# Linear attention and a top-2 mixture of experts on 8 cores: ranks written in order, two summed sets of squares, a shorter reciprocal root, and another order of late work

## The chip, the cores and the metric

The kernel runs as one program on the 8 cores of one Trainium2 chip. Each core owns one sequence of the batch (1024 tokens of 256 values) and, for the routing, looks at all 8192 tokens. The metric is the device time in microseconds of the slowest core; lower is better.

## The reference, cut to what matters

```python
xn  = layernorm(x)                        # x: 8 x 1024 x 256
# attention: 16 heads, S = sigmoid(decay) * S + k (x) v,  o = q . S, over the 1024 tokens in order
att = (o * rsqrt(mean(o * o) + 1e-6) * norm_weight) @ o_w.T
# feed-forward on all 8192 tokens
scores  = softmax(xn @ w_gate.T)                       # 8 experts
s       = (scores + expert_bias).reshape(N, 4, 2)
keep    = top-2 of the 4 groups, by the sum of a group's two scores
picks   = top-2 experts within the kept groups
routed  = rows sorted by pick, silu(r @ w1[e]) * (r @ w3[e]) @ w2[e]
shared  = silu(xn @ sw1.T) * (xn @ sw3.T) @ sw2.T
out     = shared.at[flat_idx].add(routed)
y       = x + att + ffn
```

The scattered index is the expert's number (0 to 7), as the reference has it, and so the routed outputs land in the first eight tokens. Each core therefore works out one routed row besides its own 1024 tokens. For that it needs, of all 8192 tokens, who picked which expert and the place of each pick in the order of experts (a count over all tokens).

## The kernel before, in words

The queues of the five engines are written out by hand, each in program order, with semaphores between them. Nothing is planned at run time: an instruction that waits holds all that is behind it on its engine.

**Own tokens.** Four parts of 256 tokens are normalised and transposed (lines 859, 347, 383), scanned (line 501), and multiplied by the up weights (`up_part`, line 868), gated (`silu`, line 360; `gate_mul`, line 507) and multiplied by the down weights (`d_part`) and by the output weights (`o_part`, both line 925). ScalarE drains the first three parts of both (`drain_o` line 423, `drain_d` line 428), VectorE adds them to x (`add_o_parts` line 511, `add_d_parts` line 516) and takes the fourth from PSUM itself (lines 523 and 531). SyncE then stores four parts (line 278), the first two of them after the first `add_d_parts`.

**Routing statistics.** All tokens come transposed in seven pieces of 1024 (j = 1 to 7). ScalarE squares each piece (`squares`, line 355), in two halves of 128 features each (k = 0, 1). TensorE multiplies the piece by gate weights (`route_x`) and the squares by a column of 1/256 (`route_squares`), both line 880, each one product for each of 4 groups and 2 values of k, which the profile counts as 16 matmuls of 256 columns, as it counts two for each f32 product. The result is copied by ScalarE (`copy_logits`, line 367) and transposed back (`route_transposes`, line 918).

**Routing on VectorE** comes in two batches of 32 columns (128 x 32 tokens). `route_stats` (lines 575 to 598) makes the variance and its reciprocal root: a guess by integer arithmetic and three steps of Newton, nine dependent instructions on 32 columns. `route_scale` (line 604) scales the logits, ScalarE takes the exponential (`router_exp`, line 372), `route_scores` (from line 611) adds the bias, `route_groups` (from line 625) ranks and masks the groups, `route_ranks` (from line 667) ranks the experts and gives the picks (line 694). `own_part` (line 699) and `route_rows` (lines 705 to 711) find the place and weight of the core's own pick, and `row_parts` (lines 715, 717) splits the weight in two. A batch starts when VectorE has ended the one ahead of it. ScalarE has to load another table at each change between exponential and Silu.

**Late part.** TensorE's queue has, from line 1012: shared row products, `o_part(0)`, row products, `d_part(0)`, `o_part(1)`, the row through w1 and w3 (line 1036), `d_part(1)`, four transposes (line 1044), `o_part(2)`, the counts (line 1049, which wait for both batches' picks), the transpose of a (line 1055), the 32 small shared products into the row's output (`quarters`, line 1059, which wait for POOL's `row_en`, line 330), and `d_part(2)`. VectorE reads the counts (line 822), makes the weights of 16 columns at a time (`weights`, lines 803 to 814), TensorE transposes them (`weight_transposes`, line 1078), ScalarE or VectorE copies the result (line 462; `copy_weights`, line 819), `gather(n)` multiplies (line 1094), ScalarE applies Silu (line 469), and `reduce(n)` sums (line 1109). `gather(n)` needs the copy of transposes n // 2. `o_part(3)` and `d_part(3)` are placed as halves between these. POOL has the difference of a (line 321) ahead of the row's scale (lines 326 to 330); ScalarE writes the four blocks of a (line 456) after TensorE's transpose, and the down drain and the first copy of transposes behind that. The last instructions are the products of the routed row (line 1059 again), VectorE's addition (line 850) and SyncE's store of the row.

Of the kernel before, what the change touches and what calls it, by code (L numbers as in the profile page):

```python
# [4 lines left out]
P = 128  # L5
# [29 lines left out]
OWN_PARTS = 4  # L35
OT = NT * TT // OWN_PARTS
ROW_BUFS = 4
RSQRT_GUESS = 1597463007.0

# [9 lines left out]
def build(nc, x_t, x_own, x_row, small, w_up, w_down, w_o, w1, w2, w3, identity, consts, out_own, out_row):  # L49
# [13 lines left out]
    with ctx:  # L63
# [3 lines left out]
        def sem(name):  # L67
            return ctx.enter_context(nc.semaphore(name))
# [58 lines left out]
        silu_first = sb("silu_first", [P, 1])  # L127
# [101 lines left out]
        sq_ready = sem("sq_ready")  # L229
# [54 lines left out]
        def _(pool):  # L284
# [13 lines left out]
            def token_scale(i):  # L298
# [21 lines left out]
            pool.wait_ge(a_step, 3)  # L320
            G.tensor_tensor(a_parts[:, :, 2, :], a_f[:, :].unsqueeze(1).to_broadcast([P, 4, E]),
                            a_h[:, :].bitcast(f32).unsqueeze(1).to_broadcast([P, 4, E]), ALU.subtract)\
                .then_inc(a_step, 1)

# [7 lines left out]
                .then_inc(row_en_ready, 1)  # L332

        @block.scalar
        def _(act):
# [80 lines left out]
            router_exp(1)  # L416
# [16 lines left out]
            A.activation(silu_first[:, :], power[:, :], ACT.Silu)  # L433
# [3 lines left out]
            drain_d(0)  # L437
            drain_o(1)
# [33 lines left out]
        def _(dve):  # L472
# [72 lines left out]

            route_at = [0] * NB
# [21 lines left out]
            def route_stats(b):  # L568
# [14 lines left out]
                mark(b, V.tensor_scalar(nx, x, -0.5, None, ALU.mult))  # L583
# [6 lines left out]
                for _ in range(3):  # L590
                    mark(b, V.tensor_tensor(t, y, y, ALU.mult))
                    after(b)
                    mark(b, V.tensor_tensor(t, t, nx, ALU.mult))
                    after(b)
                    mark(b, V.scalar_tensor_tensor(y, t, 1.5, y, ALU.add, ALU.mult))
                    after(b)
                if b == 0:
                    mark(b, V.memset(tok_rstd[:, 0:OWN_TILES], 1.0))
                    after(b)
# [19 lines left out]
            def route_groups(b):  # L619
# [17 lines left out]
                mark(b, V.scalar_tensor_tensor(rk[:, :, 0:2].rearrange("p t i -> p i t"), far[:, :, :, 0], -1.0,  # L637
                                               far[:, :, :, 1], ALU.mult, ALU.subtract))
# [11 lines left out]
            def route_ranks(b):  # L650
# [51 lines left out]
            def route_rows(b):  # L702
# [4 lines left out]
                V.tensor_tensor(of(b, place), of(b, pos), of(b, own_rank), ALU.add).then_inc(row_ready, 1)  # L707
                chosen = of(b, prob)[:, :, E]
# [75 lines left out]
            own_part(0)  # L784
            route_rows(0)
# [9 lines left out]
            route_rows(1)  # L795
            row_parts(1)
# [29 lines left out]
            dve.wait_ge(row_ready, 2 * NB)  # L826
            weights(0)
            weights(1)
            dve.wait_ge(res_in, 16)
# [3 lines left out]
            add_d_parts(slice(0, 4))  # L833
# [4 lines left out]
            weights(3)  # L838
            add_d_parts(slice(4, 6))
            copy_weights(3)  # L840
# [12 lines left out]
        def _(pe):  # L853
# [54 lines left out]
            def route_squares(j, stop=False):  # L908

                a, h = j // 2, j % 2  # L910
                pe.wait_ge(sq_ready, j)
                route_products(a, [wsq[:, :]] * KC, [sq_of[a][:, k, :] for k in range(KC)], slice(h, h + 1),
# [311 lines left out]
```

## Time and profile before

| what | us |
|---|---|
| median of 3 runs | 78.51 (78.08 to 78.9) |
| the profiled execution, its device time | 78.31 |
| its span on the slowest core (core 3), first to last instruction | 76.5 |
| spans of the eight cores | 75.4 to 76.5 |
| TensorE's mean granted clock on the cores | 0.998 to 1.000 |

The span ends with the store of the row; 1.8 us of the device time lie around it. Times below are from the start of core 3's span. In rows, PE is TensorE's matmuls, PEld its weight loads, DVE VectorE, ACT ScalarE and POOL GpSimd; `pair` is a pair of PSUM banks, and `xt` also names buffers that lie in its space. A row of stretches has the stretch, its length, then the busy us and instructions of PE, PEld, DVE, ACT and POOL, the granted clock as a share of full speed, the DMA's busy share and GB/s. A row of a timeline or chain has its start and its length in us.

### The profile page before, as it was taken

How to read it: one execution, taken by the hardware profiler on the slowest of the kernel's cores; microseconds unless marked ns; L12 is line 12 of the kernel's file. 1: busy time of each engine (PE TensorE's matmuls, PEld its weight loads, DVE VectorE, ACT ScalarE, POOL GpSimd, SP SyncE). 2: the span in 40 equal slices, each digit the busy share in tenths (PEclk: the TensorE clock that was granted, in tenths of full speed). 3: DMA queues.
4: the chain of work that ended last, by engine and by line, in shares of the span. 5: the costliest groups of instructions: out<-in, count | busy, mean ns of one | idle time of the engine just before them, and what ended most of it. 6: DMA issues, size and time to landing. Idle time of an engine off the chain costs nothing.

```text
span 76.5 us, 1901 instructions; the slowest of 8 cores (75.4 to 76.5 us)
## 1 busy us (share of the span) xinstructions
PE 71.2 (93%) x744; PEld 46.1 (60%) x744; DVE 59.2 (77%) x197; ACT 47.6 (62%) x69; POOL 9.7 (13%) x30
## 2 busy tenths in 40 slices
PE   3999896999999999999999999999799999999970
PEld 3999742636553453534453887358486777767750
DVE  2076767899999588699999999999989998982210
ACT  0296655399992959949493759835546644769200
POOL 6017227400000003500000200000700000000000
PEclk9999999999999999999999999999999999999999
DMA  1899999999999899830999894000000024032100
GB/s 13 248 195 276 319 305 276 306 353 351 381 304 347 308 317 349 291 116 11 302 246 296 233 385 173 17 0 0 0 9 4 0 102 172 0 137 107 39 9 1
DMA packets 4681, 13.96 MB, mean 182 GB/s; under 512 B 568, under 2 KB 832, under 8 KB 4544
## 3 DMA queue, kind: packets, MB, share of 16 engines
q1 hardware_dynamic: 4216, 13.63, 55.9%
q10 hardware_dynamic: 456, 0.21, 1.3%
q8 instruction: 6, 0.10, 0.6%
q14 instruction: 3, 0.02, 0.1%
HBM read 12.79 MB, written 1.05 MB: 181 GB/s over the span
## 4 chain that ended last, share of the span: by engine, by line
PE 75%; DMA 10%; POOL 3%; ACT 3%; DVE 2%; SPq 2%; issue 1%; POOLq 0%; DVEq 0%
PE pair L925 18%; PE pair L880 17%; PE pair L868 16%; DMA own<-x_own 10%; PE pair L1109 6%; PE pair L1094 4%; PE pair L1078 3%; PE pair L1036 2%; PE pair L1059 2%; PE pair L948 2%; ACT xn L383 1%; PE pair L859 1%; PE pair L889 1%; PE pair L918 1%; SPq L261 1%
## 5 line engine op out<-in xcount | busy, mean ns | idle before, releaser
L868 PE MATMUL pair<-xnt,wup 128*128 128x512 f32 x32 | 15.9, 611 | 0.0
L469 ACT ACTIVATE xt<-pair 128x1024 f32<-128x1024 f32 (+1 forms) x9 | 8.1, 929 | 3.9 <-PE pair L1094 3.9
L948 PE MATMUL pair<-ones 128*128 128x128 f32 x48 | 8.5, 335 | 1.3 <-DVE ones_b L722 1.3
L948 PEld LDWEIGHTS pair<-ones 128*128 128x128 f32 x48 | 7.6, 243 | 1.5 <-DVE ones_b L722 1.3
L355 ACT ACTIVATE sq_b<-xt 128x2048 f32<-128x2048 f32 x4 | 7.6, 1908 | 1.1 <-DMA xt<-x_t 1.0
L925 PE MATMUL pair<-wdn,xn 128*128 128x256 f32 x32 | 8.1, 392 | 0.0
L925 PE MATMUL pair<-wo,e_sb 128*128 128x256 f32 x32 | 8.0, 389 | 0.0
L868 PEld LDWEIGHTS pair<-xnt,wup 128*128 128x128 f32 x32 | 5.3, 190 | 4.6 <-issue 4.3
L880 PE MATMUL pair<-xt,wgx 128*32 128x256 f32 x112 | 7.4, 382 | 0.0
L925 PEld LDWEIGHTS pair<-wdn,xn 128*128 128x128 f32 x32 | 5.7, 189 | 1.7 <-issue 0.8
L925 PEld LDWEIGHTS pair<-wo,e_sb 128*128 128x128 f32 x32 | 5.7, 190 | 1.1 <-ACT xt L423 0.2
L355 ACT ACTIVATE sq<-xt 128x2048 f32<-128x2048 f32 x3 | 5.7, 1909 | 0.8 <-DMA xt<-x_t 0.8
L486 DVE BATCH_NORM_STATS2 stats<-own 128x6 f32<-128x256 f32 x8 | 3.0, 418 | 3.7 <-DMA own<-x_own 3.7
L880 PEld LDWEIGHTS pair<-xt,wgx 128*32 128x32 f32 x112 | 3.3, 109 | 3.4 <-issue 1.5
L1109 PE MATMUL pair<-xt,ws 128*32 128x128 f32 x128 | 4.9, 278 | 0.0
L383 ACT ACTIVATE xn<-own,shift,rstd 128x256 f32<-128x256 f32 x5 | 2.9, 597 | 2.9 <-POOL shift L305 2.9
L880 PE MATMUL pair<-sq_b,wsq 128*32 128x256 f32 x64 | 4.2, 380 | 0.0
L1094 PE MATMUL pair<-a_blk,ws_tr_sb 64*128 64x256 f32 x32 | 3.7, 322 | 0.0
L1109 PEld LDWEIGHTS pair<-xt,ws 128*32 128x32 f32 x128 | 3.1, 109 | 1.1 <-issue 0.3
L859 PE MATMUL pair<-ident,xn 128*128 128x128 f32 x16 | 2.5, 281 | 1.2 <-ACT xn L383 1.2
L317 POOL TENSOR_TENSOR rms<-rms,power 128x8 f32<-128x8 f32 x1 | 1.6, 1633 | 15.7 <-DVE rms L543 15.7
L428 ACT ACTIVATE xt<-pair 128x512 f32<-128x512 f32 x3 | 1.8, 598 | 2.9 <-PE pair L925 2.9
(182 smaller groups left out, 127.6 us busy)
## 6 DMA issues: line engine op xcount, KB each, us to landing
xt<-x_t SPq DMA_DIRECT2D x7, 1024.0 KB, 17.7
xt<-w SPq DMA_DIRECT2D x4, 512.0 KB, 8.2
own<-x_own SPq DMA_DIRECT2D x4, 256.0 KB, 5.8
sq<-w SPq DMA_DIRECT2D x1, 1024.0 KB, 12.7
out_own<-own SPq DMA_DIRECT2D x4, 256.0 KB
wup<-w_up SPq DMA_DIRECT2D x1, 512.0 KB, 7.6
wdn<-w_down SPq DMA_DIRECT2D x1, 256.0 KB, 21.4
wo<-w_o SPq DMA_DIRECT2D x1, 256.0 KB, 18.8
```

Of the source, the lines that this page charges most:

```text
L355: A.activation(sq_of[a][:, :, h * HALF:h * HALF + HALF], xt[:, :, HALF * j:HALF * j + HALF], ACT.Square).then_inc(sq_ready, 1)
L383: A.activation(xn[:, n, :], own[:, n, :], ACT.Identity, bias=shift[:, n:n + 1], scale=rstd[:, n:n + 1]).then_inc(xn_ready[i], 1)
L469: A.activation(s_rows[:, n % ROW_BUFS, part], z[n % 2][:, part], ACT.Silu).then_inc(row_act_ready, 1)
L486: V.bn_stats(stats[:, t, :], own[:, t, :]).then_inc(stat_step, 1)
L859: last = T.transpose(tp[i // 2][k][:, (at + t) * P:(at + t + 1) * P], xn[:, OT * i + t, k * P:(k + 1) * P], ident)
L868: last = T.matmul(up[i][2 * m + n], wup[:, k, cols], xnt[:, i, k, :], start=(k == 0), stop=(k == KC - 1))
L880: last = T.matmul(to[:, halves, :], w[:, SLOT * slot:SLOT * slot + SLOT], groups[:, c, halves, :], start=(start and j == 0), stop=(stop an ...
L925: last = T.matmul(bank_of[:, t * DIM:(t + 1) * DIM], rows_of(t, k), w[:, k, :], start=(k == 0), stop=(k == KC - 1))
L948: T.matmul(bank[6][:, 0:P], ones[:, :], ones[:, :], start=True, stop=True)
L1078: last = T.transpose(p_wst[:, j * P:(j + 1) * P], ws[:, t:t + 4, :].rearrange("p t r -> p (t r)"), ident)
L1094: last = T.matmul(z[n % 2][:, u * TILE + j * DIM:u * TILE + (j + 1) * DIM], ws_t[q][rows_u, at * P:(at + 1) * P], a_blk[rows_u, :, :].rear ...
L1109: last = T.matmul(p_acc[SLOT * c:SLOT * c + SLOT, :], ws[:, 8 * n + j, :], s_rows[:, n % ROW_BUFS, at * HID:(at + 1) * HID], start=(n == 0 ...
```

## The change

It has these parts.

1. `route_stats`: the second and third Newton steps' work is changed so that seven dependent instructions stand where nine stood. Four make a step of third order, three one of Newton. The result is 8/3 of the root, and the constant goes into the exponential's scale.
2. Ranks: three instructions (lines 637, 684, 689) walk the tokens in the outer and the rank in the inner dimension; what was written with a stride is written in order, and the inputs are read with a stride of 64 elements.
3. `sum_squares`: for pieces 5 and 6, VectorE adds the second half of the squares to the first (1024 f32 elements, in place), and `route_squares` then multiplies one half only: 8 matmuls for 16.
4. VectorE's order: in the first batch `route_scores` is ahead of the sums, with `gate_mul(0, 1)` between them; in the second, `route_places` (lines 705, 707) is split off, and the rest of `route_rows` and `row_parts` stand behind `weights(1)`. `add_d_parts(0:4)` goes behind `weights(3)`.
5. ScalarE's order: the second batch's exponential stands behind `drain_o(0)`, the row copies and `drain_d(0)`; a one-element exponential and a one-element Silu place the table loads.
6. POOL: the difference of a goes behind the row's scale.
7. TensorE's order: squares 4 to 7 and `up_part(1, 1, 0)` interleave in another way, `route_transposes(1)` one half product later. The shared products stand ahead of the counts, the transpose of a behind `d_part(2)`, `o_part(3, [0])` ahead of the first weight transposes, and `d_part(3, [0])` ahead of the second; what follows those is `gather(2)`, as the loop has it.

```diff
+SUMMED = (5, 6)
+RSQRT_UNIT = 3.0 / 8.0
@@ POOL @@
-            pool.wait_ge(a_step, 3)
-            G.tensor_tensor(a_parts[:, :, 2, :], ...
             pool.wait_ge(row_ht_ready, 2)
...
                 .then_inc(row_en_ready, 1)
+            pool.wait_ge(a_step, 3)
+            G.tensor_tensor(a_parts[:, :, 2, :], ...
@@ ScalarE @@
-                A.activation(prob[:, at, :], prob[:, at, :], ACT.Exp).then_inc(exp_ready, 1)
+                A.activation(prob[:, at, :], prob[:, at, :], ACT.Exp, scale=RSQRT_UNIT).then_inc(exp_ready, 1)
...
-            router_exp(1)
...
             drain_o(0)
-            A.activation(silu_first[:, :], power[:, :], ACT.Silu)
+            A.activation(exp_first[:, :], power[:, :], ACT.Exp)
             act.wait_ge(row_h_tr, 1)
...
             drain_d(0)
+            router_exp(1)
+            A.activation(silu_first[:, :], power[:, :], ACT.Silu)
             drain_o(1)
@@ VectorE @@
+            def sum_squares(j):
+
+                dve.wait_ge(sq_ready, j)
+                at = slice(HALF * (j % 2), HALF * (j % 2) + HALF)
+                s = sq_of[j // 2]
+                V.tensor_tensor(s[:, 0, at], s[:, 0, at], s[:, 1, at], ALU.add).then_inc(sq_added, 1)
...
-                for _ in range(3):
-                    mark(b, V.tensor_tensor(t, y, y, ALU.mult))
-                    after(b)
-                    mark(b, V.tensor_tensor(t, t, nx, ALU.mult))
-                    after(b)
-                    mark(b, V.scalar_tensor_tensor(y, t, 1.5, y, ALU.add, ALU.mult))
-                    after(b)
+                mark(b, V.tensor_tensor(t, y, y, ALU.mult))
+                after(b)
+                mark(b, V.tensor_tensor(t, t, x, ALU.mult))
+                after(b)
+                mark(b, V.scalar_tensor_tensor(t, t, -10.0 / 3.0, t, ALU.add, ALU.mult))
+                after(b)
+                mark(b, V.scalar_tensor_tensor(y, t, 5.0, y, ALU.add, ALU.mult))
+                after(b)
+                mark(b, V.tensor_tensor(t, y, y, ALU.mult))
+                after(b)
+                mark(b, V.tensor_tensor(t, t, nx, ALU.mult))
+                after(b)
+                mark(b, V.scalar_tensor_tensor(y, t, 1.5, y, ALU.add, ALU.mult))
+                after(b)
...
-                mark(b, V.scalar_tensor_tensor(rk[:, :, 0:2].rearrange("p t i -> p i t"), far[:, :, :, 0], -1.0,
-                                               far[:, :, :, 1], ALU.mult, ALU.subtract))
+                mark(b, V.scalar_tensor_tensor(rk[:, :, 0:2], far[:, :, :, 0].rearrange("p i t -> p t i"), -1.0,
+                                               far[:, :, :, 1].rearrange("p i t -> p t i"), ALU.mult, ALU.subtract))
...
-                mark(b, V.scalar_tensor_tensor(r[:, :, 0:4].rearrange("p t i -> p i t"), by_j[:, :, :, 0], -1.0,
-                                               by_j[:, :, :, 1], ALU.mult, ALU.subtract))
+                mark(b, V.scalar_tensor_tensor(r[:, :, 0:4], by_j[:, :, :, 0].rearrange("p i t -> p t i"), -1.0,
+                                               by_j[:, :, :, 1].rearrange("p i t -> p t i"), ALU.mult, ALU.subtract))
...
-                low = r_pairs[:, :, 0, :].rearrange("p x i -> p i x")
-                mark(b, V.tensor_tensor(low, low, pairs_j, ALU.subtract))
+                low = r_pairs[:, :, 0, :]
+                mark(b, V.tensor_tensor(low, low, pairs_j.rearrange("p i x -> p x i"), ALU.subtract))
...
             read_mean_squares()
+            route_scores(0)
+            sum_squares(5)
             gate_mul(0, 1)
-            route_scores(0)
+            sum_squares(6)
             route_groups(0)
...
             own_part(1)
-            route_rows(1)
-            row_parts(1)
+            route_places(1)
...
             weights(0)
             weights(1)
+            route_rows(1)
+            row_parts(1)
+            dve.wait_ge(row_ready, 2 * NB)
...
             add_o_parts(slice(0, 4))
-            add_d_parts(slice(0, 4))
             copy_weights(1)
...
             weights(3)
+            add_d_parts(slice(0, 4))
+            copy_weights(3)
             add_d_parts(slice(4, 6))
-            copy_weights(3)
@@ TensorE @@
             route_x(4, start=True)
-            route_squares(4)
             pe.wait_ge(silu_ready, 1)
             up_part(1, 0, 0)
             route_x(5)
-            route_squares(5)
-            route_x(6)
             pe.wait_ge(h_ready, 1)
             up_part(1, 0, 1)
-            route_squares(6)
+            route_squares(4)
+            route_x(6)
+            route_squares(5)
             route_x(7)
-            route_squares(7, stop=True)
             pe.wait_ge(silu_ready, 2)
             up_part(1, 1, 0, [0])
+            route_squares(6)
+            route_squares(7, stop=True)
+            up_part(1, 1, 0, [1])
             route_transposes(1)
-            up_part(1, 1, 0, [1])
             up_part(1, 1, 1)
...
             o_part(2)
-            pe.wait_ge(picked_ready, NB)
...
-            last.then_inc(count_ready, 1)
-            pe.wait_ge(zeros_set, 9)
-            pe.wait_ge(a_step, 6)
-            pe.wait_ge(h_ready, 4)
-            T.transpose(p_a, a_parts[:, :, :, :].rearrange("p t r g -> p (t r g)"), ident).then_inc(a_tr, 1)
...
             last.then_inc(row_shared, 1)
+            pe.wait_ge(picked_ready, NB)
...
+            last.then_inc(count_ready, 1)
             d_part(2)
+            pe.wait_ge(zeros_set, 9)
+            pe.wait_ge(a_step, 6)
+            pe.wait_ge(h_ready, 4)
+            T.transpose(p_a, a_parts[:, :, :, :].rearrange("p t r g -> p (t r g)"), ident).then_inc(a_tr, 1)
...
+            o_part(3, [0])
             weight_transposes(0)
-            o_part(3, [0])
+            o_part(3, [1])
             gather(0)
             gather(1)
-            o_part(3, [1])
+            d_part(3, [0])
             weight_transposes(1)
-            d_part(3, [0])
             for n in range(NTT // 8):
```

## Rows read from the trace of the kernel before

**Rows 1.** The page, busy us of each engine.
```profile
PE 71.2 (93%) x744; PEld 46.1 (60%) x744; DVE 59.2 (77%) x197; ACT 47.6 (62%) x69; POOL 9.7 (13%) x30
```
**Rows 2.** Busy time by stretches; columns as told above the rows.
```profile
52.40:56.00 3.60, 3.21 (x49) 2.42 (x47) 3.35 (x12) 2.67 (x11) 1.58 (x4) 1.00 0.00 0
56.00:71.70 15.70, 15.70 (x208) 11.36 (x201) 12.37 (x30) 9.69 (x13) 0.00 (x0) 1.00 0.19 69
```
**Rows 3.** Chain that ended last: start us, us, what; then TensorE's timeline, one line.
```profile
30.36 2.73 PE pair L880 x48
...
55.43 0.65 PE pair L1059 x32
...
61.25 0.44 PE pair L1078 x4
...
62.55 0.43 PE pair L1094 x4
...
52.64 1.89 PE L925 MATMUL pair<-wo,e_sb 128*128 128x256 f32 x8
```
**Rows 4.** Timeline of VectorE and ScalarE around the first exponential; two lines from 55 us on.
```profile
29.79 0.68 DVE L507 TENSOR_TENSOR xn<-xn,pair 128x512 f32<-128x512 f32 x1
31.25 0.42 DVE L611 TENSOR_REDUCE total<-prob 128x32 f32<-128x256 f32 x1 [0.79 <-ACT prob L372]
...
32.62 0.30 DVE L625 TENSOR_TENSOR gscore<-score 128x128 f32<-128x128 f32 x1
...
29.48 1.28 ACT L372 ACT_TABLE_LOAD   x1
30.78 0.44 ACT L372 ACTIVATE prob<-prob 128x288 f32<-128x288 f32 x1
31.12 1.90 ACT L355 ACTIVATE sq_b<-xt 128x2048 f32<-128x2048 f32 x1
...
55.30 1.13 ACT L456 ACTIVATE a_blk<-pair 32x128 fp32r<-32x128 f32 x4
58.05 0.60 ACT L428 ACTIVATE xt<-pair 128x512 f32<-128x512 f32 x1 [1.62 <-PE pair L925]
```
**Rows 5.** VectorE's groups by line and form: busy us, mean ns of one.
```profile
L539 DVE TENSOR_TENSOR xt<-xt 128x1024 f32<-128x1024 f32 x1 | 1.2, 1226 | 0.0
L536 DVE SCALAR_TENSOR_TENSOR xt<-e_sb,c_sq 128x1024 f32<-128x1024 f32 x2 | 2.5, 1280 | 0.1
L595 DVE SCALAR_TENSOR_TENSOR tok_rstd<-newton_t,tok_rstd 128x32 f32<-128x32 f32 x6 | 1.2, 192 | 0.2
L684 DVE SCALAR_TENSOR_TENSOR rank<-xt 128x128 bf16<-128x128 bf16 x2 | 1.5, 732 | 0.0
L689 DVE TENSOR_TENSOR rank<-rank,xt 128x128 bf16<-128x128 bf16 x2 | 0.9, 444 | 0.0
L637 DVE SCALAR_TENSOR_TENSOR grank<-xt 128x64 bf16<-128x64 bf16 x2 | 0.6, 292 | 0.0
L709 DVE SCALAR_TENSOR_TENSOR row_w<-own_rank,cst,prob 128x32 f32<-128x32 f32 x2 | 0.5, 268 | 0.0
```
**Rows 6.** VectorE's timeline, second batch and behind it.
```profile
41.03 0.18 DVE L575 COPY newton_t<-pair 128x32 f32<-128x32 f32 x1
...
45.12 1.28 DVE L507 TENSOR_TENSOR xn<-xn,pair 128x512 f32<-128x512 f32 x2
46.31 0.41 DVE L611 TENSOR_REDUCE total<-prob 128x32 f32<-128x256 f32 x1
...
54.06 0.43 DVE L694 TENSOR_TENSOR picked<-rank,cst 128x256 bf16<-128x256 bf16 x1
...
55.28 0.27 DVE L709 SCALAR_TENSOR_TENSOR row_w<-own_rank,cst,prob 128x32 f32<-128x32 f32 x1
...
56.14 0.28 DVE L822 TENSOR_REDUCE count<-pair 128x8 f32<-128x128 f32 x1
...
57.66 0.28 DVE L814 TENSOR_TENSOR ws<-hot,row_wl 128x128 f32<-128x128 f32 x1
```

More of the change, by code:

```diff
@@ L126, in build @@
         power = sb("power", [P, 1])
-        silu_first = sb("silu_first", [P, 1])
+        silu_first, exp_first = sb("silu_first", [P, 1]), sb("exp_first", [P, 1])
         rstd = sb("rstd", [P, NT * TT])
@@ L228, in build @@
         o_added, y_ready = sem("o_added"), sem("y_ready")
-        sq_ready = sem("sq_ready")
+        sq_ready, sq_added = sem("sq_ready"), sem("sq_added")
         x_routed, sq_routed = sem("x_routed"), sem("sq_routed")
@@ L332, in _ @@
                 .then_inc(row_en_ready, 1)
+            pool.wait_ge(a_step, 3)
+            G.tensor_tensor(a_parts[:, :, 2, :], a_f[:, :].unsqueeze(1).to_broadcast([P, 4, E]),
+                            a_h[:, :].bitcast(f32).unsqueeze(1).to_broadcast([P, 4, E]), ALU.subtract)\
+                .then_inc(a_step, 1)
         @block.scalar
@@ L582, in route_stats @@
                 mark(b, V.tensor_scalar(y.bitcast(i32), x.bitcast(i32), -0.5, RSQRT_GUESS, ALU.mult, ALU.add))
-                mark(b, V.tensor_scalar(nx, x, -0.5, None, ALU.mult))
+                mark(b, V.tensor_scalar(nx, x, -0.5 * RSQRT_UNIT * RSQRT_UNIT, None, ALU.mult))
                 after(b, 2)
@@ L588, in route_stats @@
                 after(b)
[L590 to L596 removed]
+                mark(b, V.tensor_tensor(t, y, y, ALU.mult))
[12 more added lines that the diff above has]
+                after(b)
                 if b == 0:
[L598 removed]
+                    mark(b, V.memset(tok_rstd[:, 0:OWN_TILES], 1.0 / RSQRT_UNIT))
                     after(b)
@@ L700, in own_part, with route_places @@
                                         own_one_b[:, :].unsqueeze(1).to_broadcast([P, tiles_of(b), E]), ALU.mult))
-            def route_rows(b):
+            def route_places(b):
                 after(b)
@@ L707, in route_rows @@
                 V.tensor_tensor(of(b, place), of(b, pos), of(b, own_rank), ALU.add).then_inc(row_ready, 1)
+            def route_rows(b):
                 chosen = of(b, prob)[:, :, E]
@@ L784, in _ @@
             own_part(0)
+            route_places(0)
             route_rows(0)
@@ L825, in _ @@
             dve.wait_ge(ends_sb, 1)
-            dve.wait_ge(row_ready, 2 * NB)
+            dve.wait_ge(row_ready, 3)
             weights(0)
             weights(1)
+            route_rows(1)
+            row_parts(1)
+            dve.wait_ge(row_ready, 2 * NB)
             dve.wait_ge(res_in, 16)
@@ L910, in route_squares @@
                 a, h = j // 2, j % 2
-                pe.wait_ge(sq_ready, j)
-                route_products(a, [wsq[:, :]] * KC, [sq_of[a][:, k, :] for k in range(KC)], slice(h, h + 1),
+                halves = range(KC)
+                if j in SUMMED:
+                    pe.wait_ge(sq_added, SUMMED.index(j) + 1)
+                    halves = range(1)
+                else:
+                    pe.wait_ge(sq_ready, j)
+                route_products(a, [wsq[:, :] for _ in halves], [sq_of[a][:, k, :] for k in halves], slice(h, h + 1),
                                stop=stop).then_inc(sq_routed, 1)
@@ L1046, in _ @@
             o_part(2)
-            pe.wait_ge(picked_ready, NB)
-            for q in range(NCH):
-                last = T.matmul(p_count, ones_b[:, :], picked[:, CT * q:CT * q + CT, :].rearrange("p t e -> p (t e)"),
-                                start=(q == 0), stop=(q == NCH - 1))
-            last.then_inc(count_ready, 1)
-            pe.wait_ge(zeros_set, 9)
-            pe.wait_ge(a_step, 6)
-            pe.wait_ge(h_ready, 4)
-            T.transpose(p_a, a_parts[:, :, :, :].rearrange("p t r g -> p (t r g)"), ident).then_inc(a_tr, 1)
             def quarters(w, weights, start, stop):
@@ L1069, in _ @@
             last.then_inc(row_shared, 1)
+            pe.wait_ge(picked_ready, NB)
+            for q in range(NCH):
+                last = T.matmul(p_count, ones_b[:, :], picked[:, CT * q:CT * q + CT, :].rearrange("p t e -> p (t e)"),
+                                start=(q == 0), stop=(q == NCH - 1))
+            last.then_inc(count_ready, 1)
             d_part(2)
+            pe.wait_ge(zeros_set, 9)
+            pe.wait_ge(a_step, 6)
+            pe.wait_ge(h_ready, 4)
+            T.transpose(p_a, a_parts[:, :, :, :].rearrange("p t r g -> p (t r g)"), ident).then_inc(a_tr, 1)
             def weight_transposes(q):
```

3 lines of the change are left out of this document (removed).

## The prediction

> **What bounds the kernel now.** I read the busy shares first. TensorE is busy 71.2 of 76.5 us and VectorE 59.2 [rows 1]. The stretches say more: from 56.0 to 71.7 TensorE is busy for the whole 15.70 us at the full granted clock (1.00, so 2.4 GHz), while from 52.4 to 56.0 it is busy 3.21 of 3.60, a hole of 0.39 us [rows 2]. The chain of waits is therefore TensorE's queue from 13.6 us on, apart from that hole, where the 32 small shared products (line 1059) wait for POOL's scaled row. So taking products out of TensorE's queue pays, provided that what it waits for comes earlier as well. The second view is VectorE's timeline, because TensorE's counts (line 1049) wait for the second batch's picks (line 694). The picks end at 54.49 us [rows 6], and TensorE finishes the third output product, ahead of the counts in its queue, at 54.5 [rows 3]. The two engines arrive together: VectorE has no spare time there, and an edit that is good for TensorE alone can be lost there.
>
> **The summed squares on TensorE.** Two sets of 16 products become two of 8. Three sets take 2.73 us [rows 3], 0.91 a set or 57 ns a product, and with the change-overs left out some 54 ns; 16 products fewer are 0.87 us. The new waits there do not hold. The first half set stands behind the fourth to sixth pieces' products, one full set and two up products; adding those durations from 26.5 us it is due near 34.0, and the sum it needs ends at 33.85 (next part). The second is due near 36.3 and its sum ends at 35.6. If a sum came later, the 7th piece, the up product and all behind them would wait for it one for one. The other reorderings of that stretch keep the same products. So TensorE reaches the end of its third output product at 53.65 instead of 54.5. The shared products (0.65) now follow directly, as POOL does its scaled row before the difference of a: by my count ScalarE copies its input at about 46 us, and POOL's three steps end before 48. TensorE then asks for the picks at 53.65 + 0.65 = 54.3 us.
>
> **VectorE, first batch.** The seven-step form saves two dependent steps; a step is 0.192 us and about 0.036 until the next starts [rows 5], 0.46 us a batch. In the first batch this saves nothing: the exponential is behind its table load on ScalarE (29.48 + 1.28, with 0.44 for the exponential [rows 4]), which does not depend on VectorE, and VectorE waits for it even now until 31.25 [rows 4]. The product of the gate (0.68 [rows 4]), which now fills that wait, is moved behind it, so its place in the idle time is given up. The groups start now at 32.62 [rows 4]. In front of them come, new, a sum of squares, the gate and a second sum. An addition of 1024 f32 elements is 1.226 us [rows 5]; independent instructions overlap by 0.08, so the three add 1.15 + 0.60 + 1.15 = 2.90 us. The second sum needs the sixth squares, ready at 31.12 + 1.90 = 33.0 [rows 4], ahead of its start at 34.4. There is no cover for these 2.90 us: from 32.62 to the end of the second batch's ranks each VectorE instruction starts as the one before it ends.
>
> **The ranks.** Three instructions per batch change from strided writes and in-order reads to in-order writes and far reads: 0.732, 0.444 and 0.292 us [rows 5]. From 1.226 us for 1024 elements, and 0.192 for 32, an element is 1.04 ns and the fixed part is 0.16. In-order, the three would be 0.29, 0.29 and 0.23, together 0.66 us less. That is one end. The other end is a far read: line 709 reads a column 36 bytes apart and takes 0.268 for 32 elements where line 595 takes 0.192 [rows 5], 76 ns or 2.4 ns an element. At that price the three are 0.60, 0.60 and 0.38, 0.11 us more than now. But line 709 also has a per-partition operand, which costs line 536 54 ns against line 539 [rows 5], so its reads cost 22 ns, 0.7 ns an element. Then the three are 0.38, 0.38 and 0.27, 0.44 less. I take 0.5 less per batch, next to the 0.44 of that row and a little towards the in-order end.
>
> The rewrite trades a stride in the write for a longer one in the reads. The Trainium skill, "SBUF — State Buffer", section "Door 1: The DMA port swizzle", says that SBUF has 16-byte lines, that full rate wants at least two hits in a line, and that each access to a new line is penalised. By that rule the new reads, 128 bytes apart, pay on every element. Line 709's reads, 36 bytes apart, pay 0.7 to 2.4 ns each [rows 5], and the third rival is what a full penalty would do here.
>
> **VectorE, second batch.** It starts at 41.03 + 2.90 - 0.5 = 43.43. Its statistics and scaling last now from 41.03 to 45.12 [rows 6], 4.09, less 0.46: the gates start at 47.06 and last 1.2, so scores begin at 48.26. The exponential is now behind the first drains on ScalarE: output drain, table load, row copies and first down drain are over by about 46.7, the scaled input comes at 47.15, and it ends at 47.6, hidden behind the gates with 0.6 to spare. Its Silu load, 1.28, delays the second output drain until about 49.9, needed first at 52. From scores to picks is 54.49 - 46.31 = 8.18, less 0.5: the picks end at 48.26 + 7.68 = 55.94, 1.45 late. TensorE asks for them at 54.3 and stands 1.6 us. The counts take 0.3, and the third down product starts at 56.25, where it now starts at 55.43 + 0.65 = 56.08 [rows 3]. So the 0.87 us and the hole are used up, and 0.17 is lost.
>
> The later order of VectorE gives something that nobody can use: rows of the second batch (55.28 to 56.14, 0.86 us [rows 6]) are moved behind the first weights. The weights then end at 57.94 + 1.45 - 0.86 = 58.53. TensorE asks for them only after the third down product and half of the last output product, at about 59.2, so it has no wait there.
>
> **The late products.** From here I follow the chain [rows 3]. Second weight transposes start at 61.25 and the gather behind them at 62.55, 1.30 later: 0.44 of transposes and 0.86 for VectorE's copy with its two handovers. Now half a down product of the same 0.86 lies in between and hides it. In the new order that half stands in front of the transposes and the gather directly behind: the 1.30 stay, uncovered, and 0.86 us are added. VectorE is free about 1 us before, so nothing else adds to the copy. The transpose of a, now behind the third down product, adds 0.10 on the path where it was in the hole. It also starts ScalarE's four block copies (1.13 [rows 4]) later; with the down drain of 0.60 [rows 4] and the copy of the first transposes, of the same 512 columns, behind them that is 2.4 us, against 2.3 of TensorE's products until the first gather: 0.10 more. Everything behind keeps its order, VectorE's last weights are ready in time, and the stores, which start at 68 instead of 62, are through by about 74 of 75.5 (a pair took some 3 us), so they hide behind the row's path; they would cost only if they took twice that.
>
> **Sum.** Against the profiled execution, 78.31 us (span 76.5): +0.17 + 0.86 + 0.10 + 0.10 = +1.23, 79.5 us. The median of the runs before is 78.51, 0.2 above the profiled one, which I do not add. With the ends of the ranks' cost (0.66 less to 0.11 more per batch, both batches count) it is 79.2 to 80.7; the wait of the late gather is certain by the order, its size within 0.2.
>
> **Rivals.**
> First: VectorE keeps up, and the picks are there when TensorE asks. The place is the wait for the counts; it decides from picks at 54.3 on, 1.6 us earlier than I have them. Then the third down product starts at 54.6, 1.48 earlier than now, and with the 1.06 of the late order the kernel is 0.42 faster: 77.9 us. For it speaks that TensorE is the bound and does lose 16 products and the hole; against it that 2.90 us are added to VectorE where it has no pause, while its savings there (0.46 and 1.0) are already in my sum and another 1.6 would be needed. Part of it (the ranks better than I think, ScalarE's exponential earlier on other cores, a shorter copy) gives times around the 78.3 of before.
> Second: far reads cost what line 709 shows in all, so the ranks gain nothing. The picks then end 1.2 us later than in my sum, 80.7 us. What speaks for it is that one row; against it that its per-partition operand explains most.
> Third: a far read costs as much as line 684's strided write does now, 4.5 ns an element (0.732 less 0.16, over 128 elements [rows 5]). The three become 0.73, 0.73 and 0.45, 0.44 more per batch, the picks end 1.9 us later than in my sum, and the time is 81.4 us. Line 709 speaks against it. This is the way of the line rule in the Trainium skill's "SBUF — State Buffer", cited above.
> Fourth: TensorE's clock falls after its idle 1.6 us. Products for 2 us at 1.2 GHz instead of 2.4 would add 1.0: 80.5. Against it, the clock stayed 1.00 over the present hole [rows 2].
>
> **How the numbers follow.** My forecast 0.58, VectorE keeping up in full or in part 0.22, reads at line 709's full price 0.11, at the strided write's 0.04, the clock 0.05. Some 1% (0.8 us) is what a measurement of this kernel tells from no change. My own case is 78.9 to 80.2 wide, and about a quarter of it lies within 1%: slower 0.42, same 0.16. The first rival at 77.9 is 0.5% faster, within 1%; it gets below 77.5 only where the late gather waits less than I have it as well, which I give a third of its chance (faster 0.08, same 0.14). The others are slower. Together faster 0.08, same 0.30, slower 0.62. The range 78.4 to 80.7 leaves out most of the first rival and the far end of the second.
>
> **What would show it.** Right: 8 products instead of 16 in two sets of line 880's form; VectorE idle near 1.8 us before the first batch's scores; the groups of the first batch at 35.5; the picks near 55.9 with TensorE waiting for VectorE at the counts for 1.6; a wait of 0.8 to 0.9 of the third gather for VectorE's copy. Wrong: no TensorE wait at the counts (then VectorE was cheaper than worked out); the three rank instructions at 0.6 or more; a late gather that starts right behind its transposes.

## The result, and the profile after

The changed kernel takes 79.27 us (median of 4 runs, 79.12 to 80.03), the kernel before 78.30 beside it. The ratio is 1.0135, 95% interval 1.0076 to 1.0193: slower by 1.3%, with the whole interval above 1. The profiled execution took 79.12 us where that of before took 78.31. Its slowest core is core 2, that of before core 3. The cores do not start their routing at the same moment, so times are compared below as distances on one core.

The page, which is of core 4 (span 76.7 us), has TensorE 0.4 us less busy and VectorE 0.2 more than [rows 1]; the second fence is core 2's stretch from 53.5 to 56.0 (stretch, length, then PE's busy time), which answers to the first of [rows 2].

```profile
PE 70.8 (92%) x728; PEld 46.5 (61%) x728; DVE 59.4 (77%) x195; ACT 47.9 (62%) x70; POOL 9.8 (13%) x30
```
```profile
53.50:56.00 2.50, 1.03 (x38) 0.85 (x30) 2.36 (x9) 0.75 (x2) 0.00 (x0) 1.00 0.00 0
```

The hole of 0.39 us has become one of 1.47. VectorE's timeline of the changed kernel, core 2 (start, length, in brackets the idle time before and who ended it), with the lines that answer to [rows 4] and [rows 6]:

```profile
30.88 0.42 DVE L627 TENSOR_REDUCE total<-prob 128x32 f32<-128x256 f32 x1 [2.31 <-ACT prob L373]
...
32.25 1.23 DVE L553 TENSOR_TENSOR sq<-sq 128x1024 f32<-128x1024 f32 x1
33.40 0.68 DVE L509 TENSOR_TENSOR xn<-xn,pair 128x512 f32<-128x512 f32 x1
33.99 1.22 DVE L553 TENSOR_TENSOR sq_b<-sq_b 128x1024 f32<-128x1024 f32 x1
35.13 0.28 DVE L641 TENSOR_TENSOR gscore<-score 128x128 f32<-128x128 f32 x1
...
46.54 1.28 DVE L509 TENSOR_TENSOR xn<-xn,pair 128x512 f32<-128x512 f32 x2
47.74 0.41 DVE L627 TENSOR_REDUCE total<-prob 128x32 f32<-128x256 f32 x1
...
54.94 0.42 DVE L710 TENSOR_TENSOR picked<-rank,cst 128x256 bf16<-128x256 bf16 x1
```

VectorE is idle for 2.31 us, and then does 2.88 us of new work (32.25 to 35.13) that no idle time hides. From the first scores to the last picks it takes 24.06 us (30.88 to 54.94), where it took 22.81 (31.25 to 54.06).

The idle time has a cause further back. ScalarE, core 2, with the squares that stand ahead of the exponential:

```profile
27.18 1.91 ACT L356 ACTIVATE sq<-xt 128x2048 f32<-128x2048 f32 x1 [0.98 <-DMA xt<-x_t]
```

They wait 0.98 us for the fifth piece of x to arrive. On cores 4 and 6 this wait is 0.61 and 0.68 us, on core 1 it is 0.33, and the other four have none.

TensorE's timeline of the same core shows the first half set, both waits that follow, and one for ScalarE:

```profile
33.54 0.64 PE L904 MATMUL pair<-sq,wsq 128*32 128x256 f32 x8
...
53.55 0.41 PE L1078 MATMUL pair<-wo,row_en 128*32 128x64 f32 x16
55.42 0.40 PE L1091 MATMUL pair<-picked,ones_b 128*128 128x128 bf16 x4 [1.47 <-DVE picked L710]
55.66 1.95 PE L954 MATMUL pair<-wdn,xn 128*128 128x256 f32 x8
...
60.06 0.74 PE L1122 MATMUL pair<-a_blk,ws_tr_sb 64*128 64x256 f32 x8 [0.18 <-ACT ws_tr_sb L464]
60.73 1.13 PE L954 MATMUL pair<-wdn,xn 128*128 128x256 f32 x4
61.70 0.60 PE L1106 MATMUL pair<-ident,ws 128*128 128x128 f32 x4
63.08 0.50 PE L1122 MATMUL pair<-a_blk,ws_tr_sb 64*128 64x256 f32 x4 [0.79 <-DVE ws_tr_sb L840]
```

The rank instructions, by form (busy us, mean ns), answer to three of [rows 5]:

```profile
L700 DVE SCALAR_TENSOR_TENSOR rank<-xt 128x128 bf16<-128x128 bf16 x2 | 0.8, 408 | 0.0
L705 DVE TENSOR_TENSOR rank<-rank,xt 128x128 bf16<-128x128 bf16 x2 | 0.6, 286 | 0.0
L653 DVE SCALAR_TENSOR_TENSOR grank<-xt 128x64 bf16<-128x64 bf16 x2 | 0.4, 222 | 0.0
```

They are 324, 158 and 70 ns shorter, together 0.55 us a batch.

The half set starts right behind the first sum, which ends at 33.48. That is 9.28 us behind the first routing transposes (24.26); on core 0 it is 8.97 (24.95 to 33.92). So on core 2 it came 0.31 us late.

One thing is not on the slowest core. These are ScalarE's and VectorE's timelines ahead of the second batch's scores, core 0 of the changed kernel:

```profile
43.69 0.84 ACT L423 ACTIVATE xt<-pair,rms 128x256 f32<-128x256 f32 x2 [1.38 <-PE pair L954]
44.55 1.28 ACT L433 ACT_TABLE_LOAD   x1
...
46.11 0.60 ACT L428 ACTIVATE xt<-pair 128x512 f32<-128x512 f32 x1
46.59 0.45 ACT L373 ACTIVATE prob<-prob 128x288 f32<-128x288 f32 x1
```
```profile
45.84 1.28 DVE L509 TENSOR_TENSOR xn<-xn,pair 128x512 f32<-128x512 f32 x2
47.07 0.42 DVE L627 TENSOR_REDUCE total<-prob 128x32 f32<-128x256 f32 x1
```

There the scaled input was ready about when VectorE's gates began (45.84), but ScalarE came to the exponential only at 46.59 and ended it at 47.04. Ahead of it ScalarE has an unbroken run: it waits 1.38 us for TensorE's first output product, drains it, loads the table, makes the row copies and the down drain. VectorE's gates ended within 0.1 us of the exponential. On cores 0, 3, 5 and 7 TensorE waits 0.36 to 0.38 us for the picks, on cores 1, 2, 4 and 6 it waits 0.91, 1.47, 1.14 and 1.14: the longer, the later the fifth piece of x. I had spoken of 0.6 us to spare.

### The profile page after: what moved, and what is told of

It is laid out like the page before. It is cut to its first block, busy times and chain, and to the rows that moved or that the text cites. A ratio compares the mean times of both kernels' runs of the same rounds, so it can differ in the third digit from the quotient of the medians.

```text
span 76.7 us, 1869 instructions; the slowest of 8 cores (76.1 to 77.1 us)
## 1 busy us (share of the span) xinstructions
PE 70.8 (92%) x728; PEld 46.5 (61%) x728; DVE 59.4 (77%) x195; ACT 47.9 (62%) x70; POOL 9.8 (13%) x30
## 2 busy tenths in 40 slices
DMA packets 4680, 13.95 MB, mean 182 GB/s; under 512 B 568, under 2 KB 832, under 8 KB 4544
## 3 DMA queue, kind: packets, MB, share of 16 engines
HBM read 12.79 MB, written 1.05 MB: 180 GB/s over the span
## 4 chain that ended last, share of the span: by engine, by line
DVE 30%; DMA 26%; PE 21%; ACT 8%; SPq 7%; issue 4%; DVEq 0%; ACTq 0%
DMA xt<-x_t 26%; PE pair L1137 6%; PE pair L954 5%; PE pair L1122 4%; SPq L265 4%; DVE xn L509 3%; ACT sq L356 2%; SPq L263 2%; PE pair L1106 2%; DVE xt L683 2%; ACT L373 2%; PE pair L977 2%; DVE sq_b L553 1%; ACT a_blk L458 1%; PE pair L1078 1%
## 5 line engine op out<-in xcount | busy, mean ns | idle before, releaser
L977 PE MATMUL pair<-ones 128*128 128x128 f32 x48 | 9.5, 365 | 1.3 <-DVE ones_b L741 1.3
L977 PEld LDWEIGHTS pair<-ones 128*128 128x128 f32 x48 | 8.6, 272 | 1.5 <-DVE ones_b L741 1.3
L1122 PEld LDWEIGHTS pair<-a_blk,ws_tr_sb 64*128 64x128 f32 x32 | 2.3, 184 | 2.6 <-DVE ws_tr_sb L840 1.0
L423 ACT ACTIVATE xt<-pair,rms 128x256 f32<-128x256 f32 x6 | 2.5, 468 | 2.2 <-PE pair L954 2.2
L904 PE MATMUL pair<-sq_b,wsq 128*32 128x256 f32 x56 | 3.6, 381 | 0.0
```

The source lines that it names most:

```text
L423: A.activation(o_part_sb[:, n, :], o_bank[:, t * DIM:(t + 1) * DIM], ACT.Copy, scale=rms[:, at:at + 1])\
L904: last = T.matmul(to[:, halves, :], w[:, SLOT * slot:SLOT * slot + SLOT], groups[:, c, halves, :], start=(start and j == 0), stop=(stop an ...
L977: T.matmul(bank[6][:, 0:P], ones[:, :], ones[:, :], start=True, stop=True)
L1122: last = T.matmul(z[n % 2][:, u * TILE + j * DIM:u * TILE + (j + 1) * DIM], ws_t[q][rows_u, at * P:(at + 1) * P], a_blk[rows_u, :, :].rear ...
```

## The experiments

The kernels of each group ran on one chip with the kernel before. Its median was 78.65 us beside the first four and 78.75 beside the others, so what counts is each ratio to it. "Against the changed kernel" below is the ratio divided by 1.0135, which was itself measured on another occasion and carries its own interval of 0.6% to each side. A difference from the changed kernel is therefore known to some 0.7% (0.6 us) only, and the traces have to carry its size.

**The late half product put back.**

```diff
-            d_part(3, [0])
             weight_transposes(1)
+            d_part(3, [0])
```

> The changed kernel with one exchange undone: the half down product stands behind the second weight transposes again, ahead of the third gather. My theory: the third gather's wait for VectorE's copy (0.8 us) is covered, nothing else is late next, and the kernel takes 0.8 us less than the changed one, about 78.4 us, level with the kernel before. Rival: what stands behind (Silu on ScalarE, VectorE's next weights) takes the time back, and it stays at 79.3.

Ratio 1.0023 (0.9986 to 1.0059), 1.1% or 0.9 us less than the changed kernel. TensorE's timeline, core 6:

```profile
61.05 0.65 PE L1106 MATMUL pair<-ident,ws 128*128 128x128 f32 x4
61.55 1.03 PE L954 MATMUL pair<-wdn,xn 128*128 128x256 f32 x4
62.51 0.50 PE L1122 MATMUL pair<-a_blk,ws_tr_sb 64*128 64x256 f32 x4
```

The wait is gone. From the start of the counts to that of the last block of reductions it is 14.33 us on core 6 (55.74 to 70.07), and was 15.23 in the changed kernel on core 2 (55.42 to 70.65). The 0.9 us all reach the end; nothing took them back.

**The sums in VectorE's idle time.**

```diff
             read_mean_squares()
-            route_scores(0)
-            sum_squares(5)
             gate_mul(0, 1)
+            sum_squares(5)
+            route_scores(0)
             sum_squares(6)
```

> The changed kernel with the gate product and the first sum of squares put into VectorE's idle time ahead of the first batch's scores. My theory: the second picks come about 1.3 us earlier and TensorE no longer waits for them (waits of 0.4 to 1.5 us on the cores now); the slowest core's counts start at 54.5 instead of 55.4, so 0.9 us less than the changed kernel, about 78.4. Rival: picks are not what TensorE's late part hangs on, and it stays at 79.3. If the first sum delayed the exponential or the scores, the scores would start after 30.9.

Ratio 1.0049 (1.0017 to 1.0082), 0.85% or 0.7 us less than the changed kernel. The gain is there, and 0.9 lies within what the two intervals leave open. The run showed what comes next. VectorE on core 0:

```profile
44.66 0.46 DVE L620 TENSOR_TENSOR prob<-prob,tok_rstd 128x288 f32<-128x288 f32 x1
45.03 1.28 DVE L509 TENSOR_TENSOR xn<-xn,pair 128x512 f32<-128x512 f32 x2
47.45 0.42 DVE L627 TENSOR_REDUCE total<-prob 128x32 f32<-128x256 f32 x1 [1.15 <-ACT prob L373]
```

VectorE waits 1.15 us for the exponential on this core, and 0.28 to 1.14 on the others. ScalarE has it at the end of the run of work told above, which starts when TensorE's first output product is done. TensorE's wait for the picks is now 0.35 to 0.38 us on all eight cores: a circle in which TensorE's own output product releases, by ScalarE and VectorE, the picks that it will wait for. Whether VectorE is early by 0.28 us or by 1.15, the wait is the same, so no earlier work of VectorE shortens it.

**Both.** The two edits together.

> Both edits, the half down product behind the second transposes and the first sum with the gate ahead of the scores. If the two losses are on one path and add, it is 1.7 us under the changed kernel, about 77.6 us, and 0.7 faster than the kernel before. If one of them only uncovers the other, it is 78.4 like either alone.

Ratio 0.9974 (0.9945 to 1.0003), 1.6% or 1.3 us less than the changed kernel. The sum was to be 1.7. The difference of 0.4 is within the intervals, but the traces show one that size: the wait of 0.36 to 0.37 us is left on every core, and it was not in the sum. Otherwise the two losses add, as neither uncovers the other.

**No summed squares.** `SUMMED = ()` and no `sum_squares`, the rest as changed; both sets are 16 products again.

> The changed kernel without the summed squares: both sets are 16 products again and VectorE does no sum. My theory: VectorE's picks come 2.3 us earlier, TensorE asks for them 0.87 later, TensorE is the later of the two by a little, and it is about level with the changed kernel, 79.2 (79.0 to 79.5). Rival one, TensorE alone sets the time: 0.87 more, 80.1. Rival two, VectorE alone sets the time: 77.0.

Ratio 1.0191 (1.0138 to 1.0244), 0.55% or 0.4 us more than the changed kernel, which by the two intervals can't be told from level. The traces say more. On core 0:

```profile
45.09 1.27 DVE L509 TENSOR_TENSOR xn<-xn,pair 128x512 f32<-128x512 f32 x2
49.09 0.42 DVE L627 TENSOR_REDUCE total<-prob 128x32 f32<-128x256 f32 x1 [2.72 <-ACT prob L373]
```

The 2.3 us that VectorE saves become a wait of 2.72 us for the same exponential. So TensorE's wait, 1.47 us at most, could fall only to 0.35 to 0.37, which it is on all eight cores, and TensorE's queue is 0.87 longer. From the first routing transposes to the counts every core now takes 30.58 to 30.61 us. In the changed kernel it was 29.73 to 29.75 on the four cores whose fifth piece was in time, so there the sums gained some 0.85; on cores 1, 4 and 6 it was 30.28 to 30.51, a gain of 0.1 to 0.3, and on core 2 it was 31.16, so there they cost nearly 0.6. The mean over the cores is a gain of 0.4. The theory missed the cause: with VectorE early, what TensorE waits for is the exponential on ScalarE.

**The exponential ahead of the drain**, on top of both edits. The table load stands right behind the row copy, and the exponential ahead of `drain_d(0)`.

```diff
+            A.activation(exp_first[:, :], power[:, :], ACT.Exp)
             act.wait_ge(rms_ready, 1)
             drain_o(0)
-            A.activation(exp_first[:, :], power[:, :], ACT.Exp)
...
-            drain_d(0)
             router_exp(1)
             A.activation(silu_first[:, :], power[:, :], ACT.Silu)
+            drain_d(0)
             drain_o(1)
```

> The kernel with both edits (half down product behind the second transposes, gate and first sum ahead of the scores), and on ScalarE the exponential's table load right behind the row copy and the second batch's exponential ahead of the first down drain. My theory now: with the picks no longer late by VectorE's work, they hang on the exponential behind the first down drain, and TensorE's remaining wait of 0.37 us for the picks goes: 0.37 us less than that kernel (78.6), about 78.3. VectorE's idle time in front of the second batch's scores (over 1 us) is near nothing. Rival: TensorE's wait has another cause and stays at 0.37, no change of time.

Ratio 0.9907 (0.9878 to 0.9936), 0.7% or 0.5 us less than with both edits. The two were run in different groups, each beside the kernel before. VectorE's and TensorE's timelines, core 0:

```profile
45.37 1.28 DVE L509 TENSOR_TENSOR xn<-xn,pair 128x512 f32<-128x512 f32 x2
46.56 0.41 DVE L627 TENSOR_REDUCE total<-prob 128x32 f32<-128x256 f32 x1
```
```profile
54.63 0.41 PE L1078 MATMUL pair<-wo,row_en 128*32 128x64 f32 x16
54.97 0.40 PE L1091 MATMUL pair<-picked,ones_b 128*128 128x128 bf16 x4
...
59.60 0.74 PE L1122 MATMUL pair<-a_blk,ws_tr_sb 64*128 64x256 f32 x8 [0.18 <-ACT ws_tr_sb L464]
```

The profile shows neither waiting there now, on this core or another. From the first routing transposes to the counts it is 29.30 or 29.31 us on seven cores, 0.43 to 0.51 less than with both edits; on core 5, whose fifth piece kept ScalarE waiting for 1.02 us, it is 29.54. That settles the circle: its cause was the place of the exponential and of its table load on ScalarE. The two were moved together, so which of them was needed is not shown.

**The transpose of a ahead of the counts**, on top of that.

```diff
+            pe.wait_ge(a_step, 6)
...
+            T.transpose(p_a, ...
             pe.wait_ge(picked_ready, NB)
...
             d_part(2)
-            pe.wait_ge(a_step, 6)
...
-            T.transpose(p_a, ...
```

> As both_exp, and the transpose of a stands ahead of the counts instead of behind the third down product. Theory: TensorE saves nothing in products, but ScalarE's four block copies start 2 us earlier and the first gather's wait of 0.18 us for ScalarE goes: 0.2 us less than both_exp, about 78.1. Rival: the transpose now waits for POOL's difference of a and takes the time back.

Ratio 0.9858 (0.9838 to 0.9878), 0.5% less than without it; expected were 0.2 us of the time. TensorE, core 1:

```profile
55.29 0.33 PE L1092 MATMUL pair<-ident,a_parts 128*128 128x128 f32 x1
55.46 0.39 PE L1095 MATMUL pair<-picked,ones_b 128*128 128x128 bf16 x4
55.68 1.95 PE L954 MATMUL pair<-wdn,xn 128*128 128x256 f32 x8
...
59.72 0.74 PE L1122 MATMUL pair<-a_blk,ws_tr_sb 64*128 64x256 f32 x8
```

The first gather no longer waits, and the transpose doesn't either. From the counts to the last block of reductions it is 13.95 us (55.46 to 69.41) where it was 14.32 (54.97 to 69.29) the run before: 0.37 less, of which 0.1 is paid ahead of the counts. That leaves 0.25 us by the traces; the rest of the 0.4 lies within the intervals. This version is 1.4% faster than the kernel before and the best that was run.

**The same without sums.**

> As both_exp_a, but without the summed squares: 16 products in both sets and no sums on VectorE. Theory: with the waits gone TensorE's queue sets the time, and the 16 products cost their 0.87 us: 0.87 more than both_exp_a, about 78.9. Rival: VectorE sets it still, and without the 2.3 us of sums it is not slower.

Ratio 0.9978 (0.9957 to 1.0), 1.2% or 0.95 us more than with them; 0.87 was expected. From the first routing transposes to the counts it is 30.32 us on core 0 (25.38 to 55.70) and was 29.47 with the sums (24.70 to 54.17). The profile shows no wait for the picks in either. So the summed squares are worth 0.85 to 0.95 us, once their time on VectorE no longer holds up the picks.

**The old ranks in the changed kernel.** The three instructions write with a stride again, the rest as changed.

> The changed kernel with the three rank instructions per batch in the strided form of before. Where VectorE's picks are late (they are on the slowest core), the 0.54 us that the trace shows per batch comes back twice: 1.08 more than the changed kernel, about 80.3. Rival: only the second batch's 0.54 counts, or none where the exponential behind the drain sets the picks: 79.3 to 79.8.

Ratio 1.0281 (1.024 to 1.0322), 1.4% or 1.15 us more than the changed kernel; 1.08 was expected. By form:

```profile
L700 DVE SCALAR_TENSOR_TENSOR rank<-xt 128x128 bf16<-128x128 bf16 x2 | 1.4, 720 | 0.0
L705 DVE TENSOR_TENSOR rank<-rank,xt 128x128 bf16<-128x128 bf16 x2 | 0.9, 436 | 0.0
L653 DVE SCALAR_TENSOR_TENSOR grank<-xt 128x64 bf16<-128x64 bf16 x2 | 0.6, 302 | 0.0
```

From the first scores to the last picks VectorE takes 25.17 us on core 1 (31.14 to 56.31), on the changed kernel's core 1 24.12 (30.18 to 54.30): 1.05 more. TensorE waits 1.5 to 2.3 us for the picks on every core. On the three cores whose fifth piece was in time it is 30.85 or 30.86 us from the first routing transposes to the counts, and was 29.73 to 29.75: 1.1 more. So the ranks count twice, and the exponential's place doesn't hide them. The time has one more part, on core 0, the slowest of the profiled run. The stretches there (columns as in [rows 2]; the granted clock is the third value from the end):

```profile
53.00:56.00 3.00, 0.94 (x34) 0.49 (x32) 2.90 (x12) 0.84 (x2) 0.00 (x0) 1.00 0.00 0
56.00:57.00 1.00, 0.87 (x7) 0.82 (x8) 0.93 (x5) 0.00 (x0) 0.00 (x0) 1.00 0.00 0
57.00:58.00 1.00, 1.00 (x5) 0.85 (x4) 0.90 (x4) 0.00 (x0) 0.00 (x0) 0.65 0.00 0
58.00:59.00 1.00, 1.00 (x4) 0.61 (x4) 0.93 (x5) 0.00 (x0) 0.00 (x0) 0.50 0.00 0
...
60.00:61.00 1.00, 1.00 (x5) 0.76 (x4) 0.86 (x6) 0.94 (x3) 0.00 (x0) 0.65 0.00 0
```

After a wait of 2.19 us TensorE's clock falls to the lower level (0.50, 1.2 GHz) from about 57.3 to 60.3. From the counts to the last block of reductions this core takes 16.67 us (56.13 to 72.80), core 5 takes 15.22 (56.59 to 71.81): 1.45 us for the clock, in this execution. Five of the six executions have a core whose mean granted clock is 0.976 to 0.979, as core 0's is here; the one without took 80.43 us, 0.8% or 0.6 us more than the changed kernel. So part of the 1.15 us is the clock, and that it meets the 1.08 so well is partly luck. The 1.05 to 1.1 of the traces are the ranks.

## Why the prediction came out

It forecast 79.5 us (78.4 to 80.7) and slower by 1.23 us; measured are 79.27 and 0.97 by the medians, 0.81 by the two profiled executions. Point by point, in its own steps:

**The squares on TensorE** held in the sizes: without the sums, and with no wait for the picks, TensorE's way to the counts is 0.85 us longer, against 0.87. That "the new waits there do not hold" missed on the slowest core, where the first half set was 0.31 us late. It cost nothing there, as TensorE then waited for the picks all the same.

**VectorE, first batch** held in its costs: the three instructions take 2.88 us for 2.90, and the shorter root is lost in the wait for the exponential. That wait is 2.31 us on this core, not near 1.8. The prediction took the squares ahead of the exponential as they lay on core 3 of before, 2.43 us behind the first routing transposes (25.12 to 27.55); on core 2 they lie 2.92 behind (24.26 to 27.18), 0.49 more, as they wait for the fifth piece of x. This makes core 2 the slowest: on the eight cores TensorE's wait for the picks grows with ScalarE's wait for this piece. The chain that ended last on core 2 runs from that transfer through ScalarE and VectorE to the counts, where before it ran in TensorE's queue from 13.6 us on. When a piece arrives was no term of the sum.

**Luck in the total.** From the first routing transposes to the last row products core 2 takes 49.35 us (24.26 to 73.61), core 3 of before took 47.88 (25.12 to 73.00): 1.47 more, not 1.23. Of these the later piece is 0.49, and the 0.98 that are left answer to the forecast's 1.23, mostly because VectorE came out 0.2 cheaper. Core 2 also started its routing 0.86 us earlier, which brings the span to 0.6 above that of before. The later piece and the earlier start partly cancel, and neither was foreseen.

**The ranks** held in sum: 0.55 us a batch for 0.5. The split was nearer the in-order end than line 709's row had it: 0.41, 0.29 and 0.22, for 0.38, 0.38 and 0.27. Only the first pays for its far reads, 0.12 us over the in-order 0.29, which is 0.9 ns an element. The second, whose one far input is a pair 128 bytes apart, pays nothing that can be seen, nor does the third, which reads two such pairs (0.22 for 0.23 in order). The writes that were taken away cost 4.5 ns an element 16 bytes apart and 2.2 ns 8 bytes apart (0.732 and 0.444 less 0.16, over 128 elements [rows 5]), for 1.04 in order. The Trainium skill, "SBUF — State Buffer", section "Door 1: The DMA port swizzle", says that SBUF has lines of 16 bytes, that two hits in a line give full rate and that each new line is penalised. The writes 16 bytes apart agree; those 8 bytes apart have two hits in a line and are still twice as dear as in order, and the far reads, a new line each, cost 0.9 ns an element at most, so there the measurement decides. By the third rival they would have been 0.73, 0.73 and 0.45, and 81.4 us.

**VectorE, second batch**: from the first scores to the last picks the prediction added 1.45 us; the trace has 1.25. TensorE's wait at the counts was to be 1.6 us and is 1.47 on the slowest core.

**The step that failed** is in the same part: "it ends at 47.6, hidden behind the gates with 0.6 to spare". It was read from one core. On core 2 of the changed kernel it came true (the exponential ends at 47.10, the scores start at 47.74), but on four cores there was nothing to spare. There the exponential, last in ScalarE's run behind TensorE's first output product, and not VectorE's work, sets the picks, and TensorE waits 0.36 to 0.38 us. On the slowest core VectorE's delay hid this, so the forecast stands in spite of it. It would have misled anyone who went on to mend the kernel, as it did me: the two first edits together left a wait of 0.36 us that was not in their sum, and without the sums VectorE's 2.3 us became a wait and bought TensorE nothing beyond that 0.36. `both_exp` shows the cause.

**The late products** held: 0.86 us were predicted, 0.9 came back when the half product was put back. The first gather waits 0.18 us for ScalarE where 0.10 was said. The stores end in time: the row's store is issued at 75.07, and the span ends 2.0 us behind it, as before.

**The rivals.** VectorE did not keep up; but the four cores with 0.36 us show that its case was nearer than I had it. The far reads did not cost line 709's full price. The clock did not fall in the changed kernel after 1.47 us. It did fall in five of the six executions of `old_ranks`, in the profiled one after a wait of 2.19 us. There it stayed down for some 3 us and cost 1.45, where the rival had 2 us and 1.0. So this rival is real one step further on.

**What stays open.** The ranks alone in the kernel before were not run, nor was a kernel that has each of the forms (far reads, strided write, both) beside the other. So the price of a far read is read off one instruction only, and why the second pays nothing is not known. The seven-step root, POOL's new order and the new place of the second batch's rows were not tried by themselves. No run changed when the fifth piece of x arrives; that it sets the slowest core is read from the eight cores of the traces.

## What to carry to other kernels

Work moved from the bounding engine to another is only worth its time if it lies in that engine's idle time. Here the two sums gave 0.85 us on four cores and cost nearly 0.6 on the slowest as the change had them, and gave 0.9 once one stood in the wait for the first exponential and the second exponential ahead of the drain. Ask of each consumer that is released at the end of a chain whether the chain starts in its own queue: such a wait does not shrink when the engines between get faster. The slowest core hides what is next late, so read the others too, and compare them from a common event: an early start or a late transfer on one core looks like the effect of an edit.

## What the runs showed of the hardware

The write stride costs more here than the read stride, though the written one is 8 to 16 times shorter. In bf16, 128 elements written 16 bytes apart take 0.72 to 0.73 us, 8 bytes apart 0.44; the in-order writes with inputs 128 bytes apart take 0.41 and 0.29, and a bf16 instruction of 128 elements that is in order throughout takes 0.29 as well (line 661 of the changed kernel).

TensorE's clock does not follow the length of a gap alone. In the same execution core 0 fell to half after a wait of 2.19 us, and core 5, after 2.32 us, stayed at 1.00 throughout:

```profile
57.00:58.00 1.00, 1.00 (x6) 0.87 (x6) 0.90 (x5) 0.00 (x0) 0.00 (x0) 1.00 0.00 0
58.00:59.00 1.00, 1.00 (x7) 0.85 (x6) 0.93 (x4) 0.09 (x1) 0.00 (x0) 1.00 0.00 0
```

The Trainium skill, "TensorE: Matmul & The Clock Gate", section "Part 1: The HAM clock gate (the "warmup" mystery)", says that a gate passes part of the clock's pulses by how busy the engine has lately been. The fall to exactly 0.50 on core 0 agrees. The length of this one wait does not tell which core falls, as the longer one on core 5 had no effect.

A small instruction of VectorE took 0.20 us longer than its twin while POOL multiplied the row (line 321 of the changed kernel, 42.02 to 42.51): the weight of rows took 0.47 us at 42.12 and 0.27 at 59.08.

```profile
42.12 0.47 DVE L728 SCALAR_TENSOR_TENSOR row_w<-own_rank,cst,prob 128x32 f32<-128x32 f32 x1
...
59.08 0.27 DVE L728 SCALAR_TENSOR_TENSOR row_w<-own_rank,cst,prob 128x32 f32<-128x32 f32 x1
```

On each of the eight cores one instruction of VectorE that runs beside this product is longer than its twin in the same trace, by 0.04 to 0.29 us, and it is not always the same line: on core 0 it is line 586 (0.37 for 0.19), on core 1 line 734 (0.47 for 0.18). So it goes with POOL's product and not with the instruction; no run moved the product.
